# Feed-forward of a decoder block: VectorE unpacks the down weights before it multiplies gate by up

### What does this kernel compute?

```python
# x: [4, 256, 512]; qweight_*: eight 4-bit values in each uint32, a scale and a zero per group of 128 rows
def _dequant(qw, qz, sc, g_idx):
    """GPTQ v2 dequant: W[i,j] = sc[g[i],j] * (wq[i,j] - (zq[g[i],j] + 1))."""
    ...
    return sc[g_idx] * (wq - zq[g_idx])
w_gu = _dequant(qweight_gu, qzeros_gu, scales_gu, g_idx_gu)          # [512, 2 * 1376]
inter = jnp.einsum('bsh,hf->bsf', x, w_gu)
gate, up = (inter[..., :INTER], inter[..., INTER:])                   # INTER = 1376
h = jax.nn.silu(gate) * up
w_d = _dequant(qweight_down, qzeros_down, scales_down, g_idx_down)    # [1376, 512]
return jnp.einsum('bsf,fh->bsh', h, w_d)
```

### What does the change do?

In each step VectorE's work on the down weights moves ahead of the multiplication that makes `h`. Nothing else is changed: ScalarE and GpSimd still treat `h` before the down weights, and TensorE's order is the same.

```diff
                 if f + 1 < NF:
                     unpack_part(2 * f + 3)
 
+                unpack_down(f)
                 dve.wait_ge(S["u_mm"], f + 1)
                 dve.wait_ge(S["gate"], f + 1)
                 reach(dve, S["h_hi"], f - 1)
                 reach(dve, S["h_lo"], f - 1)
                 nc.vector.scalar_tensor_tensor(out=h[0:m, b, :], in0=gate[0:m, b, :], scalar=0.5, in1=bank_up[0:m, :],
                                                op0=ALU.mult, op1=ALU.mult).then_inc(S["h"], 1)
-                unpack_down(f)
                 if f + 2 < NF:
                     unpack_part(2 * f + 4)
```

### What did one profiled run look like?

The page is one execution under the profiler, slowest core; times in us unless marked ns, Lnnn a source line. Parts: engine busy times, 40 slices in busy tenths (PEclk is TensorE's granted clock), DMA queues, the critical chain, the costliest instruction groups (busy, mean ns, idle before and its releaser), DMA issues. The chain is left out here.

```text
span 992.4 us, 16602 instructions
## 1 busy us (share of the span) xinstructions
PE 940.5 (95%) x4830; PEld 708.6 (71%) x4830; DVE 799.8 (81%) x1113; ACT 593.6 (60%) x1176; POOL 320.6 (32%) x281
## 2 busy tenths in 40 slices
PE   6899789999999999999999999999999889889995
PEld 5787667777777777777777777777777644566663
DVE  5898588889888888988988898898888655577675
ACT  6766477767776776777677677667666412223321
POOL 1331114333323324224224224324224311145543
PEclk9999899999999999999999999999999979989998
DMA  8641245453453453443453453443443173300001
GB/s 279 217 129 31 86 153 166 147 169 131 148 170 127 148 169 127 149 168 127 146 170 128 146 170 127 156 160 127 159 160 117 54 188 79 114 1 1 1 1 43
DMA packets 101478, 126.26 MB, mean 127 GB/s; under 512 B 8535, under 2 KB 76671, under 8 KB 101181
## 3 DMA queue, kind: packets, MB, share of 16 engines
q1 hardware_dynamic: 101437, 125.75, 39.4%
HBM read 124.29 MB, written 1.44 MB: 127 GB/s over the span
## 5 line engine op out<-in xcount | busy, mean ns | idle before, releaser
L41 PE MATMUL bank<-x_hi,m_w_hi 128*128 128x512 f32 x580 | 234.4, 404 | 15.8 <-DVE x_lo L449 8.3
L646 DVE SCALAR_TENSOR_TENSOR m_v<-bank,conv_w,m_v 128x510 f32<-128x510 f32 (+2 forms) x240 | 178.8, 746 | 77.9 <-ACT m_v L911 58.3
L41 PE MATMUL bank<-x_lo,m_w_hi 128*128 128x512 f32 x580 | 231.9, 400 | 0.0
L41 PE MATMUL bank<-x_hi,m_w_lo 128*128 128x512 f32 x580 | 231.5, 399 | 0.0
L1061 POOL TENSOR_TENSOR m_o_lo<-m_raw_o,m_o_hi 128x512 fp32r<-128x512 f32 x64 | 81.9, 1280 | 422.3 <-DVE m_y_lo L1010 415.5
L41 PEld LDWEIGHTS bank<-x_hi,m_w_hi 128*128 128x128 f32 x580 | 110.4, 190 | 42.8 <-DVE x_lo L449 8.3
L867 ACT ACTIVATE m_ex<-csb,ncs_tok 128x256 f32<-128x256 f32 x256 | 127.7, 499 | 9.7 <-DVE m_sc L939 9.0
L41 PEld LDWEIGHTS bank<-x_hi,m_w_lo 128*128 128x128 f32 x580 | 110.6, 191 | 27.1
L41 PEld LDWEIGHTS bank<-x_lo,m_w_hi 128*128 128x128 f32 x580 | 110.8, 191 | 25.7
L939 DVE TENSOR_TENSOR m_sc<-m_ex,cb 128x1536 f32<-128x1536 f32 x64 | 112.4, 1757 | 4.4 <-ACT m_ex L869 4.4
L41 PE MATMUL bank<-m_o_hi,m_y_hi 128*128 128x512 f32 x256 | 107.0, 418 | 0.5 <-DVE m_y_lo L1010 0.5
(11 more groups left out here) (192 smaller groups left out, 1600.1 us busy)
## 6 DMA issues: line engine op xcount, KB each, us to landing
raw_main<-in_w_main SPq DMA_DIRECT2D x64, 512.0 KB, 5.8
csb<-cs_rows SPq DMA_DIRECT2D x64, 512.0 KB, 3.8
csb<-cs_rows SPq DMA_DIRECT2D x64, 256.0 KB, 5.2
m_raw_o<-in_w_out SPq DMA_DIRECT2D x64, 256.0 KB, 5.9
raw<-in_w_side SPq DMA_DIRECT2D x17, 256.0 KB, 3.9
xt<-in_ctx_t SPq DMA_DIRECT2D x8, 256.0 KB, 4.1
a_q_gu<-in_q_gu SPq DMA_DIRECT2D x8, 256.0 KB, 5.5
k_t<-in_q_dn SPq DMA_DIRECT2D x8, 256.0 KB
```

The costliest lines, as they stand in the source:

```text
L41: ins = nc.tensor.matmul(out, w, x, start=first and n == 0, stop=last and n == len(pairs) - 1, skip_group_check=extra)
L646: return nc.vector.scalar_tensor_tensor(out=v3[:, :, k:], in0=p3[:, :, 0:SEQ - k], scalar=w, in1=v3[:, :, k:], op0=ALU.mult, op1=ALU.add)
```

### How fast was the old version?

| | us |
|---|---|
| median of three runs | 994.44 |
| lowest and highest run | 990.83, 994.75 |
| the profiled execution, its own time | 994.15 |
| its span | 992.4 |
| feed-forward loop, first gate product to last matmul, about | 864 to 981 |
| one full step of it | 10.50 |
| TensorE, VectorE, ScalarE, GpSimd busy in such a step | 10.05, 7.76, 3.12, 5.31 |

### Did it help?

Run time stayed within half a per cent, down by 0.34%.

The changed kernel takes 989.57 us (median of 10 runs, 988.15 to 990.99) where the kernel before took 993.4 us in the same comparison (median of 10, 990.83 to 994.75). The ratio is 0.9966, with a 95% interval of 0.9954 to 0.9977: faster by 0.34%, some 3.4 us, and by 2.3 to 4.6 us with the interval. The profiled execution's span went from 992.4 to 989.1 us.

A forecast was written before the change was run, and what follows sets the result against it. TensorE was taken to bound the feed-forward loop; 994.4 - 3.4 (full steps) - 0.6 (first step) + 1.2 (last step) = 991.6 us, with a range of 988.6 to 994.8.

The forecast's parts named there:

- full steps: In eight steps the gather no longer waits for the down weights: 0.43 us each, 3.4 us less.
- The first step: No down product covers the wait there, and only h leaves the path: 0.6 us less.
- the last step: h moves 1.9 us later, behind the zeros and two operations, so the last down product starts 1.2 us later.
- the taking out of the 4-bit values: Unpacking on VectorE, 1.55 us, needs nothing of the up product and leaves the path, starting at 924.03.
- the finished down weights, 926.0: Zeros arrive at 924.57; two operations of about 0.69 us finish the weights near 926.0 instead of 927.8.
- The rival, a fall of TensorE's clock: Last down product's twelve matmuls 0.2 us slower each (2.4 us), plus another gather wait: 998.0 us; no separate chance stated.

The follow-up runs named there:

- both of them filled: Changed kernel with last down weights prepared before h, first up and down weights unpacked before the gate, and their gathers moved earlier: 982.62 us against 993.8 us.

### Why was the prediction right?

**The sizes.** The prediction said 2.8 us less, from 994.4 to 991.6 us; measured were 3.4 us by the ratio, and by the medians 3.8, from 993.4 to 989.57 us. Half of the 2.0 us between 991.6 and 989.57 lies in its start: 994.4 was the median of three runs of the kernel before, and ten runs give 993.4.

**The cause.** The kernel got faster because TensorE no longer waits for the down weights that VectorE unpacks. The wait stood once in each of the eight full steps of the feed-forward loop (the steps 1 to 8 of 0 to 10, each 128 inner columns), ahead of the matmuls that spread the next weights' scales and zeros (the gather). A full step fell from 10.50 to 10.01 us, 3.9 us in all. The first step gave 0.5 us more, and the last step took 1.15 us back. The sum, 3.3 us, is what the trace shows; the medians differ by 3.8 us, where the runs of either kernel spread over 2.8 to 3.9 us.

**The full steps: right, and a little small.** The prediction took TensorE's idle time ahead of the gather, 0.43 us a step, for what could be had, 3.4 us in all; measured were 3.9. The idle time in the profile is counted from the modelled end of the last matmul, and the next instruction can start before that: where nothing waits, the gather starts 0.32 us behind the start of the last matmul, whose row says 0.39 us. The distance from start to start, 0.80 against 0.32 us, gives the true 0.48.

**Which part of the move does it: the taking out is enough.** The prediction named two operations that leave the path, h and the taking out of the 4-bit values. With only the values taken out early, and h left where it was, the kernel took 989.28 us against 993.0 us before and full steps of 9.99 us, so moving h brings nothing more in a full step. With VectorE held until the up product is done, so that only h left the way, it took 990.26 us and 10.01 us; but there the taking out got shorter too, from 1.55 to 0.49 us, so that h alone is enough is an estimate and not shown. One multiplication of 0.7 us put on VectorE ahead of the finished down weights cost nothing in a full step (10.03 us); with three (2.16 us) the kernel took 998.0 us against 994.38 us, and 0.94 us showed in each full step. The slack is 1.2 us.

**What the prediction did not see: without GpSimd there was no wait.** It counted the taking out as 1.55 us of work. It is 0.48 us, and the other 1.07 us were a collision with GpSimd's low half of the up weights. With VectorE's order as it was and only GpSimd's instruction moved behind another, the operation took 0.48 us and the kernel 989.49 us against 993.0 us, the same gain as the change. The sum was not touched by this. But the prediction's own time for the finished down weights, 926.0, was luck: it let the taking out start at 924.03 and be done when the zeros came at 924.57, which leaves it 0.54 us and not 1.55. By the same sum with 1.55 us they would have been finished near 927.0, still ahead of the 927.46 at which TensorE is free for the gather. The Trainium skill, on the page SBUF — State Buffer, section "Who interferes with whom", says that VectorE in a mode that uses two ports contends with GpSimd, that whichever issues first holds the shared pair for the whole instruction, and that the other one blocks. The trace agrees: VectorE's instruction, started 0.03 us behind GpSimd's, ended 0.28 us after GpSimd's end. That the instruction is in such a mode, no run here shows.

**The first step: right in kind, 0.5 us for 0.6.** h left the path, but a wait that it had hidden came in: TensorE gathers the zeros of the down weights only when the up weights are written, so VectorE's subtraction starts at 870.79 us. Without that wait it would have started near 870.6: in the kernel before it came at 871.24, behind an h of 0.6 us. The 0.5 us come from single traces, and this step varies with the clock: it takes 12.25 us in the two kernels with VectorE's old order, 11.75 to 11.79 us in four with the new one, and 10.68 and 10.66 us in two more whose edits lie in the last step alone.

**The last step: right in kind, and 1.15 us for 1.2 partly by luck.** The late h makes the low halves of h and of the down weights stand one behind the other on GpSimd. The end of the loop, from the last tanh to the first addition of a finished row tile, grew from 8.41 to 9.56 us. With the last step alone put back in the old order it took 8.41 us again, and the kernel 988.01 us against 993.0 us. Behind the prediction's 1.2 us stand slips that cancel: counted from the tanh, h came 1.76 us later and not 1.9; from the start of h to that of its high half pass 0.71 us and as many from there to the low half, where the prediction reckoned with 0.39 (the part of h that its row of the chain shows) and 0.63; and the low half took 1.26 us and not 1.48, which is its time in a full step of the kernel before, lengthened by meeting VectorE.

**The rival, a fall of TensorE's clock in the longer pause before the last product: it happened, and cost nothing in the trace here.** The timeline of the changed kernel has the matmuls of the last product at full speed up to the third and at half speed from the fourth:

```profile
976.89 0.41 PE L41 MATMUL bank<-a_w_hi,a_h_lo 96*128 96x512 f32 x1
977.12 0.60 PE L41 MATMUL bank<-a_w_hi,a_h_hi 96*128 96x512 f32 x1
977.52 0.63 PE L41 MATMUL bank<-a_w_lo,a_h_hi 96*128 96x512 f32 x1
977.95 0.63 PE L41 MATMUL bank<-a_w_hi,a_h_lo 96*128 96x512 f32 x1
```

Three of them finish one row tile, 1.3 us apart at half speed; VectorE then adds and normalizes that tile, and its additions start 1.7 to 2.2 us apart (977.34, 979.08, 981.26). So only the first three matmuls are on the path, and they ran at full speed. In two other kernels the clock had fallen before the second of them: with VectorE held until the up product was done the three took 1.63 us instead of 0.96, and with the weights treated first in the last step 1.46 us. So the fall can cost 0.5 to 0.7 us. The 2.4 us that the prediction gave for it were too much: in the first of these two kernels all twelve matmuls ran at half speed, and the additions still started 1.7 to 2.2 us apart (978.63, 980.37, 982.56).

### What carries over to other kernels?

When the bounding engine's only wait is short, any one change that shortens the way to it by that much can give all of it back; look for the cheapest, and check first whether the late operation is late because it meets another engine. A new order that costs nothing in the steady steps can still cost in the last one, where no other work covers it, so price the first and the last step by themselves. Here those two steps held more than the eight between them: with the change and both of them filled the kernel took 982.62 us against 993.8 us, 11.2 us less, where the change alone gave 3.4.

### What did the runs show of the hardware?

Taking 4-bit values out of a 128x512 tile takes VectorE 0.48 us alone and 1.55 us when GpSimd's subtraction has started 0.03 us earlier. What counts is when GpSimd ends: with only the values of the down weights taken out early, those of the next up weights start 0.23 us behind a subtraction on GpSimd, last 1.35 us and end 0.29 us behind it; in the kernel with both ends filled and the first down weights ahead of the gate one starts 0.44 us behind, lasts 1.13 us and ends 0.28 us behind. The multiplications and subtractions of two tiles with one of them in PSUM took 0.69 us beside GpSimd all the same.

TensorE's granted clock after a pause is not the same from run to run. The pause before the last product was 2.55 us long in the changed kernel, and the clock fell with the fourth matmul behind it; it was just as long in the kernels with one and with three more multiplications, and there the clock fell with the seventh and with the third; with VectorE held until the up product was done it was 2.64 us, and with the weights first 1.92 us, and in both the clock fell before the second. With a pause of 1.42 us, in the kernel before, it stayed at full speed for all twelve. The Trainium skill, on the page TensorE: Matmul & The Clock Gate, section "What's actually happening", has two levels, 1.2 GHz when idle and 2.4 GHz when busy; the traces agree, with matmuls started 0.43 us apart at the lower level and 0.23 us at the higher.

The first step shows the same: from the tanh of step 0 to that of step 1 the changed kernel took 11.75 us, and two kernels with edits in the last step alone took 10.68 and 10.66 us. In those the granted clock was lower from 866 to 870 us (0.57, against 0.76 in the changed kernel) and higher from 870 to 874 us (0.87 and 0.89, against 0.67). Their first tanh had started 0.55 and 0.85 us later, so their first step ended only 0.5 and 0.2 us earlier.
